# Second attention: scores and turnings of a pair's two heads interleaved on TensorE

## The chip, the cores and the metric

The kernel runs on all 8 cores of one Trainium2 chip, as one program that each core works through on its own share. The metric is the device time in microseconds of the slowest core. TensorE's clock has two levels, 1.2 and 2.4 GHz; the granted clock of a stretch is given as a share of the upper one.

## What is computed

The program is a chain of four attention layers and four feed-forward layers, with a residual sum and a layer norm after each. The change touches the second attention only (16 heads of 64 channels, rotary positions, and a bias that falls with the distance of query and key). In this kernel the sequence has 1024 positions:

```
q, k = _rope(q, c, s), _rope(k, c, s)
scores = jnp.einsum('bhqd,bhkd->bhqk', q, k) * SCALE
kb = -p * jnp.log1p(a * dist)
attn = jax.nn.softmax(scores + kb[None], axis=-1)
out = jnp.einsum('bhqk,bhkd->bhqd', attn, v)
return out.transpose(0, 2, 1, 3).reshape(Bb, Ss, H * D) @ out_w.T
```

## The kernel before

The function `l1_attention` works through the heads in 8 pairs (`hp`), and each pair in 8 turns (`n`), one for each tile of 128 queries. All five engines run their own list of instructions, in the order in which it is written; semaphores hold them together. `turn_plan` gives each turn its parts: the scores of tile `n`, the turning (transposing) of the probabilities of tile `n-2`, one job for the next pair or the output, and the values of tile `n-3`.

- **TensorE** in a turn: `scores(n)` (L1528) makes for both heads, j = 0 and 1, a 128 by 1024 block of scores, by 4 matmuls of 512 columns each, in `slots[j]`. `turned` (L1545) transposes the 128 by 1024 probabilities of both heads, 8 matmuls of 128 columns for each, in halves of 4. Then comes the job: for a lead turn (n = 0, 1, 2, 4, 5, 6) a projection of the next pair into `slots[0]` (L1361 or L1364), in turns 3 and 7 a part of the output product (L1586). Last comes `values` (L1561), 16 matmuls in two passes.
- **The turning's PSUM banks** are `t_bank = [ps_turned[0], ps_turned[1], ps_out[1], ps_turned[0]]`: head 0's first half and head 1's second half share a bank. ScalarE copies the first halves out (L1703, `t_act`), VectorE the second halves (L1644, `t_dve`). So head 0's first half waits until VectorE has copied head 1's second half of the turn before (`t_dve, 2n-1`), and head 1's second half waits until ScalarE has copied head 0's first half of this turn (`t_act, 2n`).
- **VectorE** in a turn, in this order: the sum of scores and bias with its maximum for head 0 and for head 1 (L1627, each waits for its `s_full[j]`); in turns 2, 3, 4 and 6 of a pair with a successor the low part of a rotated projection (L1418); in turns 0, 1, 2 and 4 the rotation's two products of the projection in `slots[0]` (L1373 for q, L1376 for k), whose end (`lead_free`, L1379) the next turn's scores wait for; the reciprocal of a row sum (L1615); the two copies (L1644); in turns 3 and 7 the add of an output part (L1653, `y_free`), whose end the next turn's scores wait for.
- **ScalarE** makes the exponents (L1693), copies (L1703) and the bias tables of the next pair. **GpSimd** multiplies the exponents by the reciprocals (L1494) and adds the rotation's second product to the first (L1406), after DMAs on SP's queue have moved that product across partitions.

In pair 2 VectorE has an extra operation in turns 0 to 3 (L1767), a table for the next layer. The last pair has no projections and no rotation.

Of the kernel before, what the change touches and what calls it, by code (L numbers as in the profile page):

```python
# [22 lines left out]
P = 128  # L23
# [1245 lines left out]
def l1_attention(k, tables, f1, pair):  # L1269
# [8 lines left out]
    with ExitStack() as ctx:  # L1278
        sb = lambda n, s: k.sb("l1_" + n, s, ctx=ctx)
        rope, dist, ap, w, wo = tables.rope, tables.dist, tables.ap, tables.w, tables.wo  # L1280
        with ExitStack() as c2:
            sb = lambda n, s, dt=F32: k.sb("l1_" + n, s, dt, ctx=c2)
            nbias, cols, high, low = pair.nbias, pair.cols, pair.high, pair.low
            q_rows, k_rows, v = pair.q_rows, pair.k_rows, pair.v
# [7 lines left out]
            with ExitStack() as c3:  # L1292
# [209 lines left out]
                @block.tensor  # L1502
                def _(pe):
                    for s in (*s_full, lead_full, t_full, o_full, y_full):
                        s.start(pe)

                    def body(hp, odd, plan):
                        now = hp
                        lead = any(job and job[0] == "P" for _, _, _, job, _ in plan)

                        def scores(n):

                            if n == 0 and now > 0:
                                for s in moved:
                                    pe.wait_ge(s.sem, s.at(now, MOVES - 1))
                            if n == 4 and now == 0:
                                pe.wait_ge(moved[1].sem, moved[1].at(0, MOVES - 1))
                            kind, x, back = job_before[n]
                            if kind == "Y":
                                pe.wait_ge(y_free.sem, y_free.at(hp - back, x))  # L1520
                            elif lead:
                                pe.wait_ge(lead_free.sem, lead_free.at(now, x))
                            for j in range(2):
                                pe.wait_ge(s_free[j].sem, s_free[j].at(now, n - 1))
                            for j in range(2):
                                for part in range(2):
                                    for i in range(2):
                                        mm = pe.matmul(slots[j][:, i * 512:(i + 1) * 512],  # L1528
                                                       q_rows[:, odd, j, n * P:(n + 1) * P],
                                                       k_rows[:, part, odd, j, i * 512:(i + 1) * 512],  # L1530
                                                       start=part == 0, stop=part == 1)
                                mm.then_inc(s_full[j].sem, 1)

                        def turned(n, back):

                            it = hp - back
                            for j in range(2):
                                pe.wait_ge(p_full.sem, p_full.at(it, 2 * n + j))
                                for half in range(2):
                                    free, e = (((t_dve, 2 * n - 1), (t_dve, 2 * n - 2)),  # L1540
                                               ((t_act, 2 * n - 1), (t_act, 2 * n)))[j][half]
                                    pe.wait_ge(free.sem, free.at(it, e))
                                    for c in range(4):
                                        c0 = (4 * half + c) * P
                                        mm = pe.transpose(t_bank[2 * j + half][:, c * P:(c + 1) * P],  # L1545
                                                          probs[:, ring_of(it, n), j, c0:c0 + P], k.ident[:, :])
                                    mm.then_inc(t_full.sem, 1)

                        def values(n, back):

                            it, bv, c0 = hp - back, (hp - back) % 2, (n % 4) * P
                            pe.wait_ge(t_act.sem, t_act.at(it, 2 * n + 1))
                            pe.wait_ge(t_dve.sem, t_dve.at(it, 2 * n + 1))
                            if n == 0:
                                pe.wait_ge(v_ready.sem, v_ready.at(it, 1))
                            if n % 4 == 0:
                                pe.wait_ge(o_taken.sem, o_taken.at(it, n // 4 - 1))
                            for t in range(TPB):
                                for j in range(2):

                                    mm = pe.matmul(o_bank[j * L1_D:(j + 1) * L1_D, c0:c0 + P],  # L1561
                                                   v[:, bv, t, j * L1_D:(j + 1) * L1_D],
                                                   probsT[:, n % 2, j, t * P:(t + 1) * P],
                                                   start=n % 4 == 0 and t == 0,
                                                   stop=n % 4 == 3 and t == TPB - 1, skip_group_check=True)
                            if n % 4 == 3:
                                mm.then_inc(o_full.sem, 1)

                        for n, own, t, job, v_ in plan:
                            if own:  # L1570
                                scores(n)
                            if t:
                                turned(*t)
                            if job and own:
                                pe.wait_ge(s_free[0].sem, s_free[0].at(now, n))
                            if job and job[0] == "P":
                                if job[1] == 0:
                                    pe.wait_ge(w_loaded[1 - odd], hp // 2 * 16 + 16)
                                lead_tensor(pe, 1 - odd, job[1], slots[0]).then_inc(lead_full.sem, 1)
                            elif job:  # L1580
                                x, back = job[1:]
                                it = hp - back
                                pe.wait_ge(o_taken.sem, o_taken.at(it, x))
                                pe.wait_ge(y_free.sem, y_free.at(it, x - 1))
                                for i in range(GROUP):
                                    mm = pe.matmul(slots[0][:, i * C:(i + 1) * C], oT[:, i * P:(i + 1) * P],  # L1586
                                                   wo[:, it * C:(it + 1) * C], start=True, stop=True)
                                mm.then_inc(y_full.sem, 1)
                            if v_:
                                values(*v_)  # L1590

                    turns(pe, body)
                    for g in range(NG):
                        if g == NG - 1:
                            keep_warm(pe, k.ps_turned[g % 2][:, 0:P], k.ident[:, :], k.ident[:, :], 16)
                        norm.tensor(pe, g)
# [2380 lines left out]
```

## Time and profile before

| | us |
|---|---|
| median of 3 runs (lowest, highest) | 1180.57 (1178.18, 1181.0) |
| the profiled execution | 1172.82 |
| its span, slowest core | 1171.0 |
| spans of the 8 cores | 1156.0 to 1171.0 |
| TensorE busy in the span | 1066.2 (91%) |
| VectorE, ScalarE, GpSimd busy | 799.8, 696.0, 569.8 |

The second attention runs from about 153 to 575 us of the span. In the profile PE is TensorE's matmuls and PEld its weight loads, DVE is VectorE, ACT is ScalarE, POOL is GpSimd; a q behind a name is the engine's sequencer. A row of the timeline gives the start and the length in us, the engine, the line, the operation, what it writes and reads, how many instructions are merged in the row, and in brackets how long the engine sat idle before it and what ended that. Matmuls are pipelined, so that the rows of two blocks overlap: what a block costs is the distance from its start to the next one's.

### The profile page before, as it was taken

To read this page: it belongs to the slowest core of one execution; us is meant where nothing else is said; L and a number is where in the kernel's file an instruction comes from. 1 tells how busy PE (TensorE), PEld (TensorE's weight loads), DVE (VectorE), ACT (ScalarE), POOL (GpSimd) and SP (SyncE) were. 2 spreads that over 40 slices of the span, in tenths; PEclk is the share of its full clock that TensorE was granted. 3 is DMA by queue.
4 is the path that set the end of the run, shared out by engine and by line. 5 is a ranking of instruction groups with operands and counts; after the bars stand their busy time and mean duration, and the time that the engine had idled before them with its cause. 6 is when DMAs were issued, how large, how long until landed. Compare 5 with 4: busy or idle time off the path is not lost. (4 is left out here: it accounts for less than half of the span.)

```text
span 1171.0 us, 25054 instructions; the slowest of 8 cores (1156.0 to 1171.0 us)
## 1 busy us (share of the span) xinstructions
PE 1066.2 (91%) x9740; PEld 748.1 (64%) x9740; DVE 799.8 (68%) x1683; ACT 696.0 (59%) x1345; POOL 569.8 (49%) x677
## 2 busy tenths in 40 slices
PE   5897979999999999999989888989899988997987
PEld 3677648887888888888847755665333335562457
DVE  6793567779786877866668657755778863567833
ACT  5664557868686877776457636643366663123744
POOL 6672256767676767666446316511355550242310
PEclk8799989999999999999989999999899999997999
DMA  4000135532433424240041104101511500002100
GB/s 122 2 3 1 28 79 116 162 94 64 96 80 79 96 62 114 59 101 2 1 141 43 24 1 91 30 15 31 162 42 32 199 1 8 1 8 86 39 1 5
DMA packets 46687, 67.99 MB, mean 58 GB/s; under 512 B 15530, under 2 KB 22266, under 8 KB 45930
## 3 DMA queue, kind: packets, MB, share of 16 engines
q1 hardware_dynamic: 45520, 65.72, 21.8%
q8 instruction: 78, 1.28, 0.5%
q10 hardware_dynamic: 1050, 0.68, 0.3%
q14 instruction: 39, 0.32, 0.1%
HBM read 25.09 MB, written 2.37 MB: 23 GB/s over the span
## 5 line engine op out<-in xcount | busy, mean ns | idle before, releaser
L1494 POOL TENSOR_TENSOR l_probs<-l_probs,l_row_inv 128x1024 f32<-128x1024 f32 x128 | 242.0, 1911 | 135.4 <-DVE l_row_inv L1615 135.4
L1627 DVE CUSTOM_DVE_ANT_0 l_probs<-bank,l_neg_bias 128x1024 f32<-128x1024 f32 x128 | 151.7, 1222 | 50.0 <-PE bank L1528 49.8
L1693 ACT ACTIVATE l_probs<-l_probs,l_neg_max 128x1024 f32<-128x1024 f32 x128 | 146.3, 1146 | 10.4 <-DVE l_neg_max L1627 8.7
L1528 PE MATMUL bank<-l_k_rows,l_q_rows 128*128 128x512 f32 x512 | 137.7, 411 | 10.6 <-DVEq L1379 6.9
L1703 ACT COPY l_probsT<-bank 128x512 f32<-128x512 f32 x128 | 74.7, 585 | 100.6 <-PE bank L1545 100.5
L1561 PEld LDWEIGHTS bank<-l_probsT,l_v 128*64 128x64 f32 x2048 | 110.5, 137 | 24.0 <-ACT l_probsT L1703 18.5
L1561 PE MATMUL bank<-l_probsT,l_v 128*64 128x128 f32 x2048 | 125.7, 276 | 0.0
L1545 PE MATMUL bank<-ident,l_probs 128*128 128x128 f32 x1024 | 124.5, 274 | 0.8 <-ACT l_probsT L1703 0.7
L1545 PEld LDWEIGHTS bank<-ident,l_probs 128*128 128x128 f32 x1024 | 114.3, 140 | 12.8 <-ACT l_probsT L1703 1.5
L2954 ACT ACTIVATE l_probs_T<-bank 128x512 f32<-128x512 f32 (+1 forms) x192 | 86.6, 490 | 58.9 <-PE bank L2813 57.7
L1528 PEld LDWEIGHTS bank<-l_k_rows,l_q_rows 128*128 128x128 f32 x512 | 92.4, 190 | 42.7 <-DVEq L1379 12.3
L2884 DVE TENSOR_REDUCE l_lowest<-bank 128x1 f32<-128x128 f32 (+7 forms) x128 | 92.1, 749 | 30.6 <-PE bank L2795 29.1
L1644 DVE COPY l_probsT<-bank 128x512 f32<-128x512 f32 x128 | 81.9, 680 | 2.4 <-PE bank L1545 2.4
L2791 PE MATMUL bank<-rows_k,rows_q 96*128 96x512 bf16 (+1 forms) x192 | 55.4, 344 | 12.2 <-DVE l_lowest L2884 10.9
L2717 POOL TENSOR_TENSOR rows_q<-l_low_turned,l_tile_rows 24x256 bf16<-24x256 f32 x64 | 39.1, 610 | 38.4 <-DVE l_low_turned L2902 29.6
L2748 POOL TENSOR_SCALAR_AFFINE_SELECT l_probs_T<-l_probs_T 128x128 f32<-128x128 f32 x128 | 35.3, 292 | 40.0 <-ACT l_probs_T L2954 38.2
L2813 PE MATMUL bank<-rows_q,rows_k 120*128 120x512 bf16 (+1 forms) x192 | 53.4, 336 | 1.4 <-POOL rows_q L2717 1.1
L2791 PEld LDWEIGHTS bank<-rows_k,rows_q 96*128 96x128 bf16 x192 | 15.7, 99 | 57.3 <-DVE l_lowest L2884 43.3
L3672 ACT ACTIVATE l_probs_T<-bank 128x512 f32<-128x512 f32 x64 | 37.3, 596 | 21.4 <-PE bank L3569 20.0
L2831 PE MATMUL bank<-l_probs_T,rows_v 128*32 128x128 f32 (+3 forms) x480 | 47.0, 433 | 2.3 <-POOL l_probs_T L2748 1.4
L1949 POOL TENSOR_TENSOR f1l_rot<-f1l_rot,f1l_swp 128x512 f32<-128x512 f32 x32 | 40.0, 1271 | 16.7 <-DVE f1l_swp L2265 16.7
L1615 DVE RECIPROCAL l_row_inv<-l_row_sum 128x1 f32<-128x1 f32 x128 | 20.2, 159 | 39.2 <-ACT l_probs L1693 35.1
(463 smaller groups left out, 2227.5 us busy)
## 6 DMA issues: line engine op xcount, KB each, us to landing
residual<-x_new SPq DMA_DIRECT2D x112, 64.0 KB
l_k_rows<-l_roped_high SPq DMA_DIRECT2D x56, 128.0 KB, 2.4
l_k_rows<-l_roped_low SPq DMA_DIRECT2D x56, 128.0 KB, 2.4
f_w<-in_L_w SPq DMA_DIRECT2D x2, 2304.0 KB, 12.6
f1l_v_skewed<-f1l_v SPq DMA_DIRECT2D x32, 130.0 KB, 2.4
l_q_rows<-l_roped_high SPq DMA_DIRECT2D x30, 128.0 KB, 2.4
l_q_rows<-l_roped_low SPq DMA_DIRECT2D x30, 128.0 KB, 2.4
f1w_tab<-in_F_xpos SPq DMA_DIRECT2D x2, 1024.0 KB, 6.2
```

The lines of the kernel that those rows point to most:

```text
L1494: nc.gpsimd.tensor_tensor(p, p, rinv[:, u:u + 1].broadcast_to([P, L]), ALU.mult).then_inc(p_full.sem, 1)
L1528: mm = pe.matmul(slots[j][:, i * 512:(i + 1) * 512], q_rows[:, odd, j, n * P:(n + 1) * P], k_rows[:, part, odd, j, i * 512:(i + 1) * 512], ...
L1545: mm = pe.transpose(t_bank[2 * j + half][:, c * P:(c + 1) * P], probs[:, ring_of(it, n), j, c0:c0 + P], k.ident[:, :])
L1561: mm = pe.matmul(o_bank[j * L1_D:(j + 1) * L1_D, c0:c0 + P], v[:, bv, t, j * L1_D:(j + 1) * L1_D], probsT[:, n % 2, j, t * P:(t + 1) * P], ...
L1627: nc.vector.tensor_tensor_reduce(probs[:, ring_of(now, n), j, :], slots[j][:, :], nbias[:, odd, j, c0:c0 + L], 1.0, HUGE, ALU.add, ALU.min ...
L1644: nc.vector.tensor_copy(probsT[:, x % 2, j, 512:1024], t_bank[2 * j + 1][:, :]).then_inc(t_dve.sem, 1)
L1693: nc.scalar.activation(p, p, ACT.Exp, bias=nmax[:, u:u + 1], scale=-1.0, accum_out=rsum[:, u:u + 1]).then_inc(e_full.sem, 1)
L1703: nc.scalar.copy(probsT[:, x % 2, j, 0:512], t_bank[2 * j][:, :]).then_inc(t_act.sem, 1)
L2791: mm = pe.matmul(slot[:, c0:c1], qs[0:MAX_ROW, i, j, qt * P:(qt + 1) * P], ks[0:MAX_ROW, i, j, c0:c1], start=True, stop=not causal or c1 < ...
L2813: pe.matmul(ring[bank][:, c0 - half * 512:512], ks[0:R_ROWS, i, j, kb * P:(kb + 1) * P], qs[0:R_ROWS, i, j, c0:(half + 1) * 512], start=Tr ...
L2884: v_.tensor_reduce(low[:, j, 0, qt:qt + 1], s_slot[place["scores", p, n] % 2][:, 0:seen(qt)], AX.X, ALU.min).then_inc(s_free, 1)
L2954: nc.scalar.activation(pT[:, slot_of(t - 1, n), c0:c1], ring[bank][:, c0 - half * 512:512], ACT.Exp, scale=-1.0).then_inc(e_full, 1)
```

## The change

`scores` and `turned` get the head `j` as an argument. A turn on TensorE now runs head 0's scores, head 0's turning, head 1's scores, head 1's turning, where it ran both heads' scores and then both heads' turnings. The waits that hold a turn's first scores (projections moved, `lead_free`, `y_free`) stay ahead of head 0's scores, in `scores_waits`; the wait for `s_free[1]` moves to head 1's scores. The other engines' lists stay as they are.

```diff
-                        def scores(n):
+                        def scores(n, j):
+
+                            if j == 0:
+                                scores_waits(n)
+                            pe.wait_ge(s_free[j].sem, s_free[j].at(now, n - 1))
+                            for part in range(2):
+                                for i in range(2):
+                                    mm = pe.matmul(slots[j][:, i * 512:(i + 1) * 512],
+                                                   q_rows[:, odd, j, n * P:(n + 1) * P],
+                                                   k_rows[:, part, odd, j, i * 512:(i + 1) * 512],
+                                                   start=part == 0, stop=part == 1)
+                            mm.then_inc(s_full[j].sem, 1)
+
+                        def scores_waits(n):
...
-                            for j in range(2):
-                                pe.wait_ge(s_free[j].sem, s_free[j].at(now, n - 1))
-                            for j in range(2):
-                                for part in range(2):
...
-                        def turned(n, back):
+                        def turned(n, back, j):
...
                         for n, own, t, job, v_ in plan:
-                            if own:
-                                scores(n)
-                            if t:
-                                turned(*t)
+                            for j in range(2):
+                                if own:
+                                    scores(n, j)
+                                if t:
+                                    turned(*t, j)
```

TensorE in turn 3 of a pair, before. `ident` is the identity that transposes, `l_probs` the probabilities, `bank` a PSUM bank; `turned_taken_dve` and `turned_taken_act` are `t_dve` and `t_act`, `scores_taken` is `s_free`, `lead_taken` is `lead_free`:

```order
L1528 MATMUL bank<-l_k_rows,l_q_rows 128x512 [waits l1a_scores_taken1,l1a_scores_taken0,l1a_lead_taken]
L1528 MATMUL bank<-l_k_rows,l_q_rows 128x512 x7
L1545 MATMUL bank<-ident,l_probs 128x128 [waits l1a_turned_taken_dve,l1a_probs_ready]
L1545 MATMUL bank<-ident,l_probs 128x128 x3
L1545 MATMUL bank<-ident,l_probs 128x128 [waits l1a_turned_taken_dve]
L1545 MATMUL bank<-ident,l_probs 128x128 x3
L1545 MATMUL bank<-ident,l_probs 128x128 [waits l1a_turned_taken_act,l1a_probs_ready]
L1545 MATMUL bank<-ident,l_probs 128x128 x3
L1545 MATMUL bank<-ident,l_probs 128x128 [waits l1a_turned_taken_act]
L1545 MATMUL bank<-ident,l_probs 128x128 x3
L1586 MATMUL bank<-l_wo,l_oT 128x128 [waits l1a_y_added,l1a_out_taken,l1a_scores_taken0]
```

The same turn on TensorE with the change:

```order
L1518 MATMUL bank<-l_k_rows,l_q_rows 128x512 [waits l1a_scores_taken0,l1a_lead_taken]
L1518 MATMUL bank<-l_k_rows,l_q_rows 128x512 x3
L1547 MATMUL bank<-ident,l_probs 128x128 [waits l1a_turned_taken_dve,l1a_probs_ready]
L1547 MATMUL bank<-ident,l_probs 128x128 x3
L1547 MATMUL bank<-ident,l_probs 128x128 [waits l1a_turned_taken_dve]
L1547 MATMUL bank<-ident,l_probs 128x128 x3
L1518 MATMUL bank<-l_k_rows,l_q_rows 128x512 [waits l1a_scores_taken1]
L1518 MATMUL bank<-l_k_rows,l_q_rows 128x512 x3
L1547 MATMUL bank<-ident,l_probs 128x128 [waits l1a_turned_taken_act,l1a_probs_ready]
L1547 MATMUL bank<-ident,l_probs 128x128 x3
L1547 MATMUL bank<-ident,l_probs 128x128 [waits l1a_turned_taken_act]
L1547 MATMUL bank<-ident,l_probs 128x128 x3
```

Head 0's turning, with its wait for VectorE's copies, stands four scores earlier, and head 1's scores stand behind it.

VectorE in turns 2 and 3 before, from the low part of turn 2 to the maximum of head 1 in turn 3:

```order
L1418 TENSOR_TENSOR l_roped_low<-l_rot,l_roped_high 128x512 [waits l1a_high_ready]
L1376 TENSOR_TENSOR x_new<-bank,l_rope 128x512 [waits l1a_low_ready,l1a_lead_full]
L1376 TENSOR_TENSOR l_rot<-bank,l_rope 128x512
L1615 RECIPROCAL l_row_inv<-l_row_sum 128x1 [waits l1a_rot_first,l1a_exp_done]
L1644 COPY l_probsT<-bank 128x512 [waits l1a_turned_full] x2
L1615 RECIPROCAL l_row_inv<-l_row_sum 128x1 [waits l1a_exp_done]
L1627 ISA l_probs,l_neg_max<-bank,l_neg_bias 128x1024 [waits l1a_scores_full0,l1a_turned_full]
L1627 ISA l_neg_max 128x1
L1627 ISA l_probs,l_neg_max<-bank,l_neg_bias 128x1024 [waits l1a_scores_full1,l1a_turned_full]
```

And with the change:

```order
L1418 TENSOR_TENSOR l_roped_low<-l_rot,l_roped_high 128x512 [waits l1a_high_ready]
L1376 TENSOR_TENSOR x_new<-bank,l_rope 128x512 [waits l1a_low_ready,l1a_lead_full]
L1376 TENSOR_TENSOR l_rot<-bank,l_rope 128x512
L1618 RECIPROCAL l_row_inv<-l_row_sum 128x1 [waits l1a_rot_first,l1a_exp_done]
L1647 COPY l_probsT<-bank 128x512 [waits l1a_turned_full] x2
L1618 RECIPROCAL l_row_inv<-l_row_sum 128x1 [waits l1a_exp_done]
L1630 ISA l_probs,l_neg_max<-bank,l_neg_bias 128x1024 [waits l1a_scores_full0,l1a_turned_full]
L1630 ISA l_neg_max 128x1
L1630 ISA l_probs,l_neg_max<-bank,l_neg_bias 128x1024 [waits l1a_scores_full1,l1a_turned_full]
```

Nothing moves on VectorE; only the line numbers shift. Two copies stand ahead of head 0's maximum of the next turn.

## Rows read from the trace of the kernel before

**Rows 1.** Busy us by stretch: PE, PEld, DVE, ACT, POOL, then clock, DMA, GB/s.

```profile
155.00:570.00 415.00, 406.89 (x3697) 338.95 (x3695) 317.23 (x610) 310.37 (x544) 276.30 (x178) 0.99 0.35 83
```

**Rows 2.** Waits between 155 and 570 us: total us, times, longest.

```profile
PEld bank L1528 <- issue: 8.2, 48, 0.2
```

**Rows 3.** Timeline, pair 3, turn 6: TensorE's blocks and VectorE's maxima.

```profile
353.30 2.13 PE L1528 MATMUL bank<-l_k_rows,l_q_rows 128*128 128x512 f32 x8
...
354.11 0.63 PE L1528 MATMUL bank<-l_k_rows,l_q_rows 128*128 128x512 f32 x2
...
354.73 1.23 DVE L1627 CUSTOM_DVE_ANT_0 l_probs<-bank,l_neg_bias 128x1024 f32<-128x1024 f32 x1 [0.82 <-PE bank L1528]
...
355.04 0.39 PE L1528 MATMUL bank<-l_k_rows,l_q_rows 128*128 128x512 f32 x1
...
355.27 1.93 PE L1545 MATMUL bank<-ident,l_probs 128*128 128x128 f32 x16
...
355.88 1.22 DVE L1627 CUSTOM_DVE_ANT_0 l_probs<-bank,l_neg_bias 128x1024 f32<-128x1024 f32 x1
...
357.04 1.06 PE L1364 MATMUL bank<-l_w,xT 128*128 128x128 f32 x8
```

**Rows 4.** Timeline, pair 4, end of turn 0: VectorE's copies and turn 1's scores.

```profile
372.81 1.27 DVE L1644 COPY l_probsT<-bank 128x512 f32<-128x512 f32 x2
...
373.09 2.12 PE L1528 MATMUL bank<-l_k_rows,l_q_rows 128*128 128x512 f32 x8
```

**Rows 5.** Timeline, pair 4, from turn 2 to the start of turn 5.

```profile
383.26 1.27 POOL L1406 TENSOR_TENSOR l_rot<-l_rot,residual 128x512 f32<-128x512 f32 x1
...
383.38 1.70 DVE L1418 TENSOR_TENSOR l_roped_low<-l_rot,l_roped_high 128x512 fp32r<-128x512 f32 x1
...
385.19 0.69 DVE L1376 TENSOR_TENSOR x_new<-bank,l_rope 128x512 f32<-128x512 f32 x1
...
385.80 0.68 DVE L1376 TENSOR_TENSOR l_rot<-bank,l_rope 128x512 f32<-128x512 f32 x1
...
386.59 2.12 PE L1528 MATMUL bank<-l_k_rows,l_q_rows 128*128 128x512 f32 x8 [0.28 <-DVEq L1379]
...
386.71 1.27 DVE L1644 COPY l_probsT<-bank 128x512 f32<-128x512 f32 x2
...
391.58 1.28 POOL L1406 TENSOR_TENSOR l_rot<-l_rot,residual 128x512 f32<-128x512 f32 x1 [0.97 <-DMA residual<-x_new]
...
393.23 2.11 PE L1528 MATMUL bank<-l_k_rows,l_q_rows 128*128 128x512 f32 x8
...
399.80 1.43 PE L1528 MATMUL bank<-l_k_rows,l_q_rows 128*128 128x512 f32 x5
```

**Rows 6.** Timeline, pair 2, turn 3, to the scores of turn 4.

```profile
279.48 2.11 PE L1528 MATMUL bank<-l_k_rows,l_q_rows 128*128 128x512 f32 x8 [0.73 <-DVEq L1379]
...
283.26 1.21 DVE L1627 CUSTOM_DVE_ANT_0 l_probs<-bank,l_neg_bias 128x1024 f32<-128x1024 f32 x1
...
284.40 0.68 DVE L1418 TENSOR_TENSOR l_roped_low<-l_rot,l_roped_high 128x512 fp32r<-128x512 f32 x1
...
286.99 1.20 PE L1528 MATMUL bank<-l_k_rows,l_q_rows 128*128 128x512 f32 x4 [0.54 <-DVE x_tok L1653]
```

**Rows 7.** Timeline, pair 3, end of turn 7: the output add and the next scores.

```profile
365.13 0.16 DVE L1615 RECIPROCAL l_row_inv<-l_row_sum 128x1 f32<-128x1 f32 x1 [0.22 <-ACT l_probs L1693]
365.21 0.67 DVE L1653 TENSOR_TENSOR x_tok<-x_tok,bank 128x512 f32<-128x512 f32 x1
...
366.52 2.11 PE L1528 MATMUL bank<-l_k_rows,l_q_rows 128*128 128x512 f32 x8
```

**Rows 8.** Timeline, pair 0, turn 2: low part, GpSimd's add, the next scores.

```profile
170.46 0.85 DVE L1418 TENSOR_TENSOR l_roped_low<-l_rot,l_roped_high 128x512 fp32r<-128x512 f32 x1
...
170.72 1.72 POOL L1406 TENSOR_TENSOR l_rot<-l_rot,residual 128x512 f32<-128x512 f32 x1
...
172.94 1.43 PE L1528 MATMUL bank<-l_k_rows,l_q_rows 128*128 128x512 f32 x5 [1.44 <-DVEq L1379]
```

More of the change, by code:

```diff
@@ L1522, in scores @@
                                 pe.wait_ge(lead_free.sem, lead_free.at(now, x))
-                            for j in range(2):
-                                pe.wait_ge(s_free[j].sem, s_free[j].at(now, n - 1))
-                            for j in range(2):
-                                for part in range(2):
[L1527 to L1532, printed above, removed]
@@ L1534, in turned @@
-                        def turned(n, back):
-                            it = hp - back
[L1537 to L1547, printed above, removed]
+                        def turned(n, back, j):
+                            it = hp - back
+                            pe.wait_ge(p_full.sem, p_full.at(it, 2 * n + j))
+                            for half in range(2):
+                                free, e = (((t_dve, 2 * n - 1), (t_dve, 2 * n - 2)),
+                                           ((t_act, 2 * n - 1), (t_act, 2 * n)))[j][half]
+                                pe.wait_ge(free.sem, free.at(it, e))
+                                for c in range(4):
+                                    c0 = (4 * half + c) * P
+                                    mm = pe.transpose(t_bank[2 * j + half][:, c * P:(c + 1) * P],
+                                                      probs[:, ring_of(it, n), j, c0:c0 + P], k.ident[:, :])
+                                mm.then_inc(t_full.sem, 1)
```

## The prediction

> **What bounds the kernel now.** I went from the stage to the turn. The busy times of the stage come first [rows 1]: between 155 and 570 us TensorE is busy 406.9 of 415.0 us at a granted clock of 0.99; VectorE has 317, ScalarE 310, GpSimd 276 us. So the stage is as long as TensorE's list of work, and a new order has 8.1 us of idle time to win back at most. The waits [rows 2] and the timeline [rows 3 to 8] come second and third. What a new order can do is make TensorE wait where it doesn't now. I write S for the start of a turn's scores and count turns n = 0 to 7 in head pairs 0 to 7; the turns of pairs 1, 3, 4, 5 and 6 repeat to a few hundredths, so one of each kind stands in the rows.
>
> In a turn [rows 3] TensorE starts the scores at S = 353.30 and the turnings at 355.27 (8 scores: 1.97), and the next work at 357.04 (16 turnings: 1.77, so 0.11 each). The fourth score starts at 354.11; the row of two ends its second one 0.63 later, a single one lasts 0.39, so the fifth starts 0.24 after the fourth, at S+1.05. VectorE starts the maximum of head 0 at 354.73 = S+1.43, which is 0.62 after the fourth score's start, and that of head 1 at 355.88 = S+2.58: not when the scores are there, but when VectorE is through with head 0.
>
> VectorE is the engine to watch. In turns 0, 1, 2 and 4 it also does a rotation (L1373 or L1376), and only then copies the turned probabilities out of PSUM. Those copies end in the *next* turn: 372.81+1.27 = 374.08 against S = 373.09, that is S+0.99, after turn 0 [rows 4] (turn 1 alike), and 386.71+1.27 = 387.98 against 386.59, S+1.39, after turn 2 [rows 5]. The first turning needs the bank that the last copy empties (`t_dve, 2n-1`). In the old order it comes at S+1.97, so the wait has always been over.
>
> **The change part by part.** *Instructions.* None is added or removed; each turn has 8 scores and 16 turnings as before. Score to turning costs 0.23 between starts, which is a score's own step ((355.04-354.11)/4 = 0.23), and turning to the next matmul 0.11, a turning's own step [rows 3]. I price the one extra change of each kind at 0. The row of before nearest to a dearer one is the 0.17 us that weight loads sit idle at the start of scores, 48 times in 8.2 us [rows 2], but there the work before is the value matmuls, with 64 columns; the turnings have the scores' own 128 by 128 shape. On the other side an extra change could hide a turning's step and give back its 0.11. Both ends stay for the rivals.
>
> *Head 1's scores come later.* Its block starts after 8 turnings, at S+1.05+8x0.11 = S+1.92; its fourth score at S+1.92+3x0.23 = S+2.62; its maximum can start 0.62 later, S+3.24. That is 0.66 later than S+2.58, in every turn. VectorE's list behind it (low part, rotation, copies, output add, all in order) moves by 0.66 wherever nothing else holds it. ScalarE copies head 0's bank earlier and head 1's at the old time, so its exponents stay; GpSimd's products are wanted two turns later and have that time. The wait of head 1's second turning on ScalarE's copy gets a block of scores ahead of it and can only shrink.
>
> *The first turning comes 0.92 earlier* (S+1.05 for S+1.97) and now meets VectorE's copies. From the end of a VectorE instruction to the matmul that it releases takes 0.11 (385.80+0.68 = 386.48, scores at 386.59 [rows 5]); a turning needs its weight load too, so I take 0.07 for the signal and 0.11 for the load. Behind the waiting turning, on the same in-order queue, stand head 1's scores and the rest of the turn.
>
> Now the turns of a regular pair (1, 3, 4, 5, 6):
> - Turn 0: nothing. The copies of turn 7 are done long before, and the rotation waits for its own matmul, which keeps its time.
> - Turn 1: the bank is free at S+0.99; first turning at S+1.17 instead of S+1.05: **+0.12** on TensorE.
> - Turn 2: the same 0.12, but hidden. This turn ends when the rotation does: the low part starts at 383.38, takes 1.70 beside GpSimd's L1406 (383.26 to 384.53) and so ends at 385.08, and the next scores wait for the rotation's end at 386.48 (0.28 of idle) [rows 5]. With 0.78 of delay it starts at 384.16, still inside L1406, and ends behind it as now: **0**.
> - Turn 3: the bank is free at S+1.39; first turning at S+1.57, **+0.51** for all behind it. Head 1's maximum starts at S+3.24+0.51 = S+3.75. The trace of before has this very turn: in pair 2, where an extra table scaling holds VectorE up, the maximum starts at 283.26 = S+3.78, the low part at 284.40, and the scores of turn 4 at 286.99 = S+7.51, held by the output add (L1653) [rows 6]. Regular turn 3 lasts 393.23-386.59 = 6.64 [rows 5]. So 7.48 for 6.64: **+0.84**, the 0.51 inside it.
> - Turn 4: no wait in front. Head 1's maximum leaves VectorE at S+3.24+1.15 = S+4.39 (355.88-354.73 = 1.15 apart [rows 3]). The low part alone takes 0.68 [rows 6] and ends at S+5.07; the rotation follows 0.11 later and takes 1.29 (385.08 to 385.19, then to 386.48 [rows 5]), the next scores 0.11 after that, at S+6.58; now they start at 399.80-393.23 = S+6.57: **0**. But the copies, which start 0.23 after the rotation's end (S+6.47) and last 1.27, end at S+7.97, next S+1.39.
> - Turn 5: so its first turning waits as in turn 3: **+0.51**. Nothing of VectorE's is due at its end.
> - Turn 6: 0. Turn 7: the reciprocal ahead of the output add idles 0.22 now, so of the 0.66 the add (365.21, 0.67 long) moves by 0.44 and ends at 366.32; with 0.11 for the signal the next scores could start at 366.43, and start at 366.52 [rows 7]: 0, with 0.1 to spare.
>
> A regular pair pays 0.12+0.84+0.51 = 1.47; five pay 7.4. Pair 2, whose turns 2 and 3 VectorE already sets, pays 0.12 in turn 1 and, its rotation of turn 4 moving less, about 0.3 in turn 5 (an estimate between 0 and the 0.51 of a regular one): 0.4. Pair 0 is started cold: in turn 2 the low part, now at 170.46, would come 0.66 later, at 171.12, into L1406 (from 170.72, 1.27 long) and end about 0.55 after it (as 385.08 against 384.53 [rows 5]), at 172.54; the rotation 0.11 later takes 1.29, and the scores follow 0.11 later, at 174.05 instead of 172.94 [rows 8]: 1.1, and with its turns 3 and 5 about 1.4. Pair 7 has no rotation: 0. Sum **9.2 us**, all inside this stage, on every core alike.
>
> The profiled execution took 1172.82 us (span 1171.0), so it would take 1182.0. It is 7.8 us under the median of the runs, 1180.57; the sum is set on the median: **1189.8 us**, 0.8% slower.
>
> **The rivals.** *A. GpSimd gets in first (1196).* In turn 3 L1406 starts at 391.58 = S+4.99 [rows 5], and my low part starts at S+3.75+1.14 = S+4.89. If the turning's wait costs 0.1 more than I priced, the low part finds L1406 running and ends 0.55 after it, at S+4.99+1.28+0.55 = S+6.82 instead of S+5.57: 1.25 more in five pairs, 6.2 us. For it: the margin is a tenth. Against: in pair 2 the low part came first from nearly the same place, S+4.92, and took 0.68 [rows 6]. The Trainium skill ("SBUF — State Buffer", Who interferes with whom) says that a VectorE operation with two SBUF inputs and a GpSimd one that reads SBUF block each other in full, the first to issue winning; the 1.70 against 0.68 of the same operation agrees, and by that rule the order of those two starts decides between 1190 and 1196.
>
> *B. The extra changes cost (1200).* If each of the some 62 turns pays the 0.17 of a start of scores, 10.5 us come on top. Against it: the shape, above.
>
> *C. TensorE itself gets faster (1176).* If each of the two extra changes in a turn lets a turning's step (0.11) run under a score, 62 x 0.22 = 13.6 us come back and the sum is -4.4; it decides from 9.2/62 = 0.15 a turn, and with one of the two alone the sum is +2.4. For it: weight loads are busy 339 of 415 us only [rows 1], so there is room. Against: both changes already cost exactly one step of the block before [rows 3], so nothing is left to hide. The Trainium skill ("Perfetto Trace Analysis", Identifying the Most-Contended Engine) judges TensorE's headroom by that weight load share and not by matmul busy time; by it the stage would have a sixth to spare, which is where C would draw its gain.
>
> *D. The copies are not late (1184).* If the turning's wait costs nothing (VectorE's copies seen as done sooner than I read), turn 3 still pays the 0.66 of the add (some 0.6), and pair 0 its 1.1: about 4 us.
>
> **How the numbers follow.** Forecast 0.54, A 0.22, B 0.08, C 0.08, D 0.08. About 0.3%, 3.5 us, is what a measurement of this kernel tells from no change. C goes half to faster and half to within, and most of D, at 4 us, lies at the bound: 0.05 of it within. So faster 0.04, same 0.09, slower 0.87. The range reaches from just under D, 1183.5, to B's end, 1200.
>
> **What would show it.** In the profile after: TensorE rows with an idle time released by the copies (VectorE L1647) ahead of the first turning in turns 1, 3 and 5, of 0.1 to 0.5 us; head 1's maximum at S+3.24 in quiet turns; turn 3 at 7.4 to 7.6 us and waiting for the output add; turns 0, 4, 6, 7 at their old length; the last pair unchanged. A turn 3 of 8.7 says A. Quiet turns longer by 0.1 to 0.2 say B, shorter C. If turn 5 keeps its length and turn 3 shows only 0.6, D.

## The result and the profile after

The changed kernel takes **1191.8 us** (median of 4 runs, 1190.0 to 1192.8) where the kernel before took 1179.4 beside it (4 runs, 1177.9 to 1181.0): a ratio of **1.010, 95% interval 1.008 to 1.013**. It is 1% slower. The profiled execution took 1191.07 us, its slowest core 7 a span of 1189.3. In the experiments further down some cores ran at a granted clock of about 0.90 to 0.95 through other stages, in the kernel before too, so that whole times scatter (its medians beside them: 1211.9, 1221.9 and 1210.7 us) and the experiments are read by lengths inside the second attention, which repeat.

The second attention, from the start of the first turn's scores to the start of the last turn's, grew from 414.06 us (median of the eight cores, 413.2 to 415.6) to 425.18 (423.1 to 430.1). That is 11.1 us more, where the time grew by 12.4. The two are not parts of one sum: the time is the slowest core's, and the profiled executions also differ outside the stage (the first scores start at 149.3 us in the median core, before at 146.5). TensorE's busy time in the window of [rows 1], here on core 7 (clock 0.98; columns as there):

```profile
155.00:570.00 415.00, 398.31 (x3571) 327.10 (x3572) 304.24 (x587) 299.48 (x529) 269.47 (x173) 0.98 0.34 83
```

8.1 us of idle time have become 16.7. Where they sit, the waits of the same window say (engine, line, who is waited for: total us, times, longest). Before, on core 6, two of them read:

```profile
PE bank L1528 <- DVE x_tok L1653: 0.5, 1, 0.5
PE bank L1545 <- ACT l_probsT L1703: 0.3, 1, 0.3
```

After, on core 7:

```profile
PEld bank L1518 <- issue: 8.3, 47, 0.4
PE bank L1518 <- DVEq L1379: 7.4, 8, 2.8
...
PE bank L1547 <- ACT l_probsT L1706: 5.1, 2, 3.1
...
PE bank L1547 <- DVE l_probsT L1647: 2.0, 6, 0.3
PE bank L1518 <- DVE x_tok L1656: 1.8, 6, 0.3
```

The first row is that of [rows 2], nearly unchanged: the starts of scores cost what they did. New are the turnings (L1547) that wait for VectorE's copies. Grown are the scores' waits for the output add (six instead of one) and the turnings' for ScalarE, by one long wait that belongs to pair 1 (below). The timeline of turn 3 of pair 4, which answers to [rows 5], S = 395.90:

```profile
395.90 1.21 PE L1518 MATMUL bank<-l_k_rows,l_q_rows 128*128 128x512 f32 x4 [0.16 <-DVEq L1379]
...
396.02 1.27 DVE L1647 COPY l_probsT<-bank 128x512 f32<-128x512 f32 x2
...
397.43 1.06 PE L1547 MATMUL bank<-ident,l_probs 128*128 128x128 f32 x8 [0.32 <-DVE l_probsT L1647]
...
398.25 1.17 PE L1518 MATMUL bank<-l_k_rows,l_q_rows 128*128 128x512 f32 x4
...
399.64 1.23 DVE L1630 CUSTOM_DVE_ANT_0 l_probs<-bank,l_neg_bias 128x1024 f32<-128x1024 f32 x1 [1.07 <-PE bank L1518]
...
400.79 0.69 DVE L1418 TENSOR_TENSOR l_roped_low<-l_rot,l_roped_high 128x512 fp32r<-128x512 f32 x1
400.85 1.77 POOL L1406 TENSOR_TENSOR l_rot<-l_rot,residual 128x512 f32<-128x512 f32 x1 [0.92 <-DMA residual<-x_new]
...
402.66 0.67 DVE L1656 TENSOR_TENSOR x_tok<-x_tok,bank 128x512 f32<-128x512 f32 x1
...
403.38 1.21 PE L1518 MATMUL bank<-l_k_rows,l_q_rows 128*128 128x512 f32 x4 [0.30 <-DVE x_tok L1656]
```

The copies end at S+1.39, the first turning starts at S+1.53 instead of S+1.05, head 1's maximum at S+3.74, the low part at S+4.89, 0.06 ahead of GpSimd's add at S+4.95, and the next scores wait for the output add until S+7.48. Turn 4 (S = 403.38) and the start of turn 5:

```profile
406.61 1.22 DVE L1630 CUSTOM_DVE_ANT_0 l_probs<-bank,l_neg_bias 128x1024 f32<-128x1024 f32 x1 [0.56 <-PE bank L1518]
...
407.76 0.69 DVE L1418 TENSOR_TENSOR l_roped_low<-l_rot,l_roped_high 128x512 fp32r<-128x512 f32 x1
408.36 0.68 DVE L1376 TENSOR_TENSOR x_new<-bank,l_rope 128x512 f32<-128x512 f32 x1
...
409.87 1.27 DVE L1647 COPY l_probsT<-bank 128x512 f32<-128x512 f32 x2
...
409.95 1.20 PE L1518 MATMUL bank<-l_k_rows,l_q_rows 128*128 128x512 f32 x4
```

The maximum is at S+3.23; the rotation follows the low part without a gap; the copies end at 411.14, 1.19 after the start of turn 5 at 409.95. Turn lengths of pair 4 (medians of the eight cores, us), and the lengths of the pairs:

| | 0 | 1 | 2 | 3 | 4 | 5 | 6 | 7 |
|---|---|---|---|---|---|---|---|---|
| turns of pair 4, before | 6.57 | 6.57 | 6.92 | 6.64 | 6.57 | 6.61 | 6.61 | 6.61 |
| turns of pair 4, after | 6.56 | 6.69 | 6.93 | 7.48 | 6.56 | 6.92 | 6.60 | 6.58 |
| pairs, before | 52.86 | 53.12 | 54.47 | 53.12 | 53.13 | 53.13 | 53.13 | |
| pairs, after | 55.75 | 55.48 | 54.82 | 54.33 | 54.33 | 54.33 | 54.32 | |

Pairs 0 and 1 lose more than the regular 1.20. **Pair 0**, core 1, turns 2 and 3 and a stretch inside turn 3 (columns as in [rows 1]; times from the span's start):

```profile
163.78:171.09 7.31, 4.88 (x27) 3.44 (x27) 5.33 (x9) 7.15 (x13) 4.98 (x3) 1.00 0.20 47
171.09:178.43 7.34, 7.34 (x56) 6.07 (x56) 5.13 (x11) 4.69 (x9) 5.02 (x3) 0.77 0.42 99
171.50:175.00 3.50, 3.50 (x14) 2.78 (x13) 2.28 (x5) 2.06 (x4) 3.50 (x2) 0.51 0.68 160
```

The same two turns on core 1 of the kernel before:

```profile
156.25:162.43 6.18, 4.74 (x27) 3.48 (x27) 4.67 (x9) 5.81 (x11) 5.42 (x3) 1.00 0.24 59
162.43:168.44 6.01, 5.92 (x57) 4.94 (x57) 5.80 (x12) 6.01 (x12) 4.89 (x3) 1.00 0.53 128
```

Turn 2 is 1.13 longer and turn 3 another 1.33. In turn 3 the granted clock falls to 0.51 (the 1.2 GHz level) for 3.5 us. What lies ahead of that fall:

```profile
167.76 1.27 POOL L1406 TENSOR_TENSOR l_rot<-l_rot,residual 128x512 f32<-128x512 f32 x1
...
168.14 1.44 DVE L1418 TENSOR_TENSOR l_roped_low<-l_rot,l_roped_high 128x512 fp32r<-128x512 f32 x1
...
171.09 1.70 PE L1518 MATMUL bank<-l_k_rows,l_q_rows 128*128 128x512 f32 x4 [2.43 <-DVEq L1379]
```

The low part comes into GpSimd's add, as forecast, and TensorE waits 2.43 us for the rotation where it waited 1.44. Six cores have this fall in turn 3. On cores 4 and 7 it comes within turn 2 instead. That turn takes 8.18 there, and turn 3, at the full clock, 6.22. Core 4, its turn 3 and the stretch of the fall:

```profile
164.78:171.01 6.23, 5.89 (x57) 4.83 (x57) 5.10 (x11) 5.33 (x10) 4.92 (x3) 1.00 0.51 118
...
156.90:160.40 3.50, 3.50 (x14) 2.96 (x13) 1.23 (x2) 3.00 (x6) 3.50 (x2) 0.51 0.32 75
```

So of the 1.33 us that turn 3 loses, some 1.1 (7.33 in the median less 6.22) come with the clock. What makes it fall is not shown. The wait alone does not decide it: in e4 (below) the same turn follows waits of 2.25 to 2.31 us on all eight cores, and the clock falls in it on six of them. Core 7's turn 4, 10.44 us long, goes the way of pair 1 below: its moves land late (GpSimd waits 2.85), a turning waits 2.03 for ScalarE's copy, and the clock falls to 0.51 behind it; why they land late there is open.

**Pair 1**, turn 2, lasts 6.9 to 14.4 us on the eight cores (before: 6.9 to 8.6). On core 7, whose span is the longest, it lasts 11.65, from 221.33. SyncE's queue ahead of it, and then the turn's own rows:

```profile
204.62 0.58 SPq L1788 DMA_DIRECT2D f_mask<-in_F_mask  x1
...
214.38 0.62 SPq L1471 DMA_DIRECT2D l_w<-in_L_qkv  x1
215.04 7.87 SPq L1386 DMA_DIRECT2D residual<-x_new  x8
```

```profile
223.18 1.29 POOL L1406 TENSOR_TENSOR l_rot<-l_rot,residual 128x512 f32<-128x512 f32 x1 [4.91 <-DMA residual<-x_new]
...
224.51 0.62 ACT L1413 CAST l_roped_high<-l_rot 128x512 fp32r<-128x512 f32 x1 [3.41 <-POOL l_rot L1406]
...
227.39 1.04 ACT L1706 COPY l_probsT<-bank 128x512 f32<-128x512 f32 x2
...
228.00 0.96 PE L1547 MATMUL bank<-ident,l_probs 128*128 128x128 f32 x4 [3.10 <-ACT l_probsT L1706]
```

Ahead of the rotation's moves SyncE issues eleven loads in 10.4 us, ten of them weights and tables of later stages. The moves land late, GpSimd waits 4.91 us for them, ScalarE's high part waits for GpSimd, its copy of the turned probabilities stands behind that, and the turning behind the copy. Behind that wait of 3.10 us the granted clock falls once more (core 7):

```profile
228.20:231.60 3.40, 3.40 (x16) 1.90 (x16) 0.89 (x2) 3.40 (x7) 1.65 (x2) 0.50 0.62 144
```

It falls in this turn on the three cores where the turn is longest (14.40, 10.94 and 11.65 us) and on none of the others, which take 8.3 at most. Late issue is not the main part of the delay: only cores 0 and 7 issue the moves late, by 0.9 and 1.5 us, and on the other six GpSimd's add still starts 10.9 to 14.4 us after the pair's start (10.1 to 10.2 on all eight in e8 below).

### The profile page after: what moved, and what is told of

It is laid out like the page before. It is cut to its first block and busy times, and to the rows that moved or that the text cites. A ratio compares the mean times of both kernels' runs of the same rounds, so it can differ in the third digit from the quotient of the medians.

```text
span 1189.3 us, 25047 instructions; the slowest of 8 cores (1171.2 to 1189.3 us)
## 1 busy us (share of the span) xinstructions
PE 1077.9 (91%) x9740; PEld 751.8 (63%) x9740; DVE 799.9 (67%) x1683; ACT 694.9 (58%) x1345; POOL 571.8 (48%) x677
## 3 DMA queue, kind: packets, MB, share of 16 engines
q8 instruction: 78, 1.28, 0.5%
## 5 line engine op out<-in xcount | busy, mean ns | idle before, releaser
L1630 DVE CUSTOM_DVE_ANT_0 l_probs<-bank,l_neg_bias 128x1024 f32<-128x1024 f32 x128 | 156.4, 1223 | 88.8 <-PE bank L1518 87.3
L1518 PE MATMUL bank<-l_k_rows,l_q_rows 128*128 128x512 f32 x512 | 154.7, 426 | 11.9 <-DVEq L1379 7.4
L1696 ACT ACTIVATE l_probs<-l_probs,l_neg_max 128x1024 f32<-128x1024 f32 x128 | 146.4, 1147 | 10.9 <-DVE l_neg_max L1630 9.1
L1547 PE MATMUL bank<-ident,l_probs 128*128 128x128 f32 x1024 | 134.8, 275 | 8.6 <-ACT l_probsT L1706 5.8
L1547 PEld LDWEIGHTS bank<-ident,l_probs 128*128 128x128 f32 x1024 | 118.2, 141 | 32.4 <-issue 12.3
L1518 PEld LDWEIGHTS bank<-l_k_rows,l_q_rows 128*128 128x128 f32 x512 | 88.9, 193 | 37.9 <-DVEq L1379 11.1
L3734 DVE TENSOR_REDUCE l_lowest<-bank 128x1 f32<-128x1024 f32 x32 | 38.3, 1214 | 11.6 <-PE bank L3557 11.5
```

The lines of the kernel that those rows point to most:

```text
L1518: mm = pe.matmul(slots[j][:, i * 512:(i + 1) * 512], q_rows[:, odd, j, n * P:(n + 1) * P], k_rows[:, part, odd, j, i * 512:(i + 1) * 512], ...
L1630: nc.vector.tensor_tensor_reduce(probs[:, ring_of(now, n), j, :], slots[j][:, :], nbias[:, odd, j, c0:c0 + L], 1.0, HUGE, ALU.add, ALU.min ...
L1696: nc.scalar.activation(p, p, ACT.Exp, bias=nmax[:, u:u + 1], scale=-1.0, accum_out=rsum[:, u:u + 1]).then_inc(e_full.sem, 1)
```

## The experiments

Lengths are medians of the eight cores, and a regular pair is 3 to 6. Two theories stand against each other: **the bank** (the first turning meets VectorE's last copies, and head 1's maximum is late behind it) and **the changes** (going from scores to turnings and back twice costs in itself).

**e7, the wait alone**, on the kernel before: the old order, with head 1's scores held until the last copies are done.

```diff
                                 for i in range(4):
...
+                                if j and t:
+                                    pe.wait_ge(t_dve.sem, t_dve.at(hp - t[1], 2 * t[0] - 1))
```

> The kernel before, old order, with one wait more: TensorE waits for VectorE's last copy of the turn before ahead of head 1's scores, where the changed kernel's first turning waits for it. Head 1's scores and the turnings keep their places. If the early wait alone costs, turns 1 and 5 go from 6.58 to 6.7, turn 3 from 6.64 to about 7.1, a regular pair from 53.1 to 53.8, the time up by some 4 us. If only head 1's late scores cost, nothing changes.

A regular pair 53.86 for 53.13, so +0.73; turns 1, 3 and 5 at 6.71, 7.14 and 6.74 (+0.14, +0.50, +0.13), and the others within 0.01. Turn 3 of pair 4 on core 7:

```profile
378.74 1.27 DVE L1646 COPY l_probsT<-bank 128x512 f32<-128x512 f32 x2
...
380.06 1.19 PE L1530 MATMUL bank<-l_k_rows,l_q_rows 128*128 128x512 f32 x4 [0.24 <-DVE l_probsT L1646]
...
381.47 1.22 DVE L1629 CUSTOM_DVE_ANT_0 l_probs<-bank,l_neg_bias 128x1024 f32<-128x1024 f32 x1 [0.19 <-PE bank L1530]
```

Without any interleaving the wait makes 0.73 of the 1.20. In pair 0, whose length scatters from core to core (52.1 to 53.2 before), turns 3 to 5 are 0.22, 0.26 and 0.14 longer, turn 2 is not, and the clock does not fall in turn 3: the wait alone is not pair 0's main loss.

**e11, the new order only in turns 0, 4, 6 and 7**, the old one in 1, 2, 3 and 5.

```diff
-                            for j in range(2):
-                                if own:
+                            if own and n in (1, 2, 3, 5):
+                                for j in range(2):
...
```

> The changed kernel with the old order in turns 1, 2, 3 and 5, and the new one only in turns 0, 4, 6 and 7 (and in the tail), where VectorE's copies are done in time and no low part is late. If the loss is in the waits of those four turns, a regular pair lasts 53.0 to 53.1 and pair 0 about 52.9, as before, and the second attention about 414 to 415 us. If interleaving itself costs (more changes between scores and turnings), a regular pair keeps half of its 1.2 us of loss or more.

A regular pair takes 53.04, 0.09 less than before, and pair 0 52.81. Four turns with two more changes each lose nothing and gain some 0.02 a turn: the changes theory falls. Pair 1's turn 2 is up to 14.6 us here too, so that delay is not tied to the order in the turn that it hits. The stage comes to 415.78 (413.3 to 420.4).

**e1, ScalarE's two first halves share a bank**, so that the first turning needs ScalarE's copy, long done, and not VectorE's last.

```diff
-                t_bank = [k.ps_turned[0], k.ps_turned[1], k.ps_out[1], k.ps_turned[0]]
+                t_bank = [k.ps_turned[0], k.ps_turned[1], k.ps_turned[0], k.ps_out[1]]
...
-                                free, e = (((t_dve, 2 * n - 1), (t_dve, 2 * n - 2)),
-                                           ((t_act, 2 * n - 1), (t_act, 2 * n)))[j][half]
+                                free, e = (((t_act, 2 * n - 1), (t_dve, 2 * n - 2)),
+                                           ((t_act, 2 * n), (t_dve, 2 * n - 1)))[j][half]
```

> The changed kernel with another sharing of PSUM banks: both first halves (ScalarE's copies) share one bank, each second half (VectorE's copies) has its own, so that the first turning of a turn no longer waits for VectorE's last copy of the turn before. Nothing else differs. If the early wait for that copy is a term of the loss (turns 1, 3 and 5 of a pair now last 6.69, 7.48 and 6.92 us), turn 1 goes to 6.57, turn 5 to 6.60, and turn 3 to about 6.97, since head 1's late maximum still pushes the output add; a regular pair goes from 54.3 to about 53.4, the time to about 1187. If the loss lies in the extra changes between scores and turnings, or in the first pairs' transfers alone, the turns and the time stay as in the changed kernel, 1192.

Turns 1 and 5 are cured (6.57, 6.59), but turns 2, 3 and 4 take 7.00, 7.51 and 6.97, and a regular pair 54.38: no gain. Turn 3 of pair 4, core 3 (S = 385.44):

```profile
386.47 1.04 PE L1547 MATMUL bank<-ident,l_probs 128*128 128x128 f32 x8
...
388.44 0.58 ACT L1706 COPY l_probsT<-bank 128x512 f32<-128x512 f32 x1
...
389.17 1.06 PE L1547 MATMUL bank<-ident,l_probs 128*128 128x128 f32 x8 [0.72 <-ACT l_probsT L1706]
```

The first turning is free at S+1.03; head 1's now waits for the copy that empties its bank, which ScalarE reaches at S+3.00 behind its bias tables. The wait changed its engine.

**e2, e1 with VectorE's output add moved ahead of its copies.**

```diff
+                            if own and job and job[0] == "Y":
...
+                                nc.vector.tensor_tensor(x_, x_, slots[0][:, 0:512], ALU.add).then_inc(y_free.sem, 1)
```

> As e1_bank, and in turns 3 and 7 VectorE does the output add before the two copies of turned probabilities. If the rest of turn 3's loss is head 1's late maximum reaching the next scores through the output add, turn 3 goes from 6.97 to 6.6, a regular pair to about 53.1 as before the change, and the time to about 1185, with only the first two pairs' loss left. If something else lengthens turn 3, it stays at 6.97.

In the regular pairs turn for turn e1's lengths (turn 3 at 7.51, a pair 54.39). With ScalarE in the way the add holds nobody.

**e3 and e4, the low part put between the two maxima**, e3 on e1, e4 on the kernel before.

```diff
+                                    if j == 0 and hp < PAIRS - 1 and n in low_at:
+                                        lead_low(dve, hp + 1, low_at[n])
...
-                            if own and hp < PAIRS - 1 and n in low_at:
-                                lead_low(dve, hp + 1, low_at[n])
```

> As e1_bank, and VectorE does the low part (turns 2, 3, 4, 6) between the maxima of head 0 and head 1, where the new order leaves it idle for 0.6 us, instead of after both. The low part of turn 2 then runs ahead of GpSimd's add (S+3.59) and no longer waits for it: turn 2 from 6.92 to 6.58, turn 3 to 6.6; a regular pair about 52.7, below the 53.1 of the kernel before. Time about 1180 if the first pairs keep their loss of some 4 us, 1177 if not.

> The kernel before (old order on TensorE) with the low part between the two maxima. In the old order there is no idle gap there, head 1's maximum starts 0.6 later as in the new order, but no turning waits. Turn 2 goes from 6.92 to 6.58, turn 3 stays at 6.6: a regular pair 52.7, time about 1177. If it equals e3_bank_lowgap, the interleaving itself is worth nothing; if the interleaving is needed to hide the low part, this one is slower than that by some us.

e3 stays at 54.39, e4 is 0.67 a pair worse than before (53.80, turn 3 at 7.62). Turn 3 of pair 4 in e4, core 3:

```profile
384.09 3.74 POOL L1494 TENSOR_TENSOR l_probs<-l_probs,l_row_inv 128x1024 f32<-128x1024 f32 x2 [1.59 <-DVE l_row_inv L1615]
...
386.38 2.00 DVE L1418 TENSOR_TENSOR l_roped_low<-l_rot,l_roped_high 128x512 fp32r<-128x512 f32 x1
```

The gap between the maxima lies inside GpSimd's products, and the low part takes 2.00 us there for 0.69 elsewhere.

**e5, the halves exchanged between the engines**: VectorE copies head 0's first half and head 1's second, each from a bank of its own use, ScalarE the two in the middle.

```diff
-                t_bank = [k.ps_turned[0], k.ps_turned[1], k.ps_out[1], k.ps_turned[0]]
+                t_bank = [k.ps_turned[1], k.ps_turned[0], k.ps_out[1], k.ps_turned[0]]
...
-                                free, e = (((t_dve, 2 * n - 1), (t_dve, 2 * n - 2)),
+                                free, e = (((t_dve, 2 * n - 2), (t_dve, 2 * n - 1)),
```

**e6, e5 with the output add ahead of the copies**, as in e2.

> The changed kernel with head 0's two halves swapped between the engines that copy them out: VectorE copies head 0's first half, out of a bank of its own, ScalarE its second half, out of the bank that it shares with head 1's second half. The first turning of a turn then waits only for VectorE's first copy of the turn before, and the wait for the last one stands four turnings (0.44 us) later. In e1_bank the wait on VectorE was gone, but ScalarE's late copies (turns 2 to 4) held the third four turnings at S+3.25 to 3.73; here they have till the last four. If the wait for VectorE's last copy is the loss: turn 1 6.57, turn 5 6.60, turn 3 about 7.0 to 7.1 (head 1's late maximum and the output add), turn 2 still 6.93, turn 4 6.57: a regular pair about 53.5 for 54.3. If the waits just pass from engine to engine whatever the banks, it stays near 54.3.

> As e5_halves, and VectorE adds the output part of turns 3 and 7 ahead of its two copies. If what is left in turn 3 is head 1's late maximum reaching the next scores through the output add, turn 3 goes to 6.6 to 6.9 (the upper end if TensorE still waits there for ScalarE), and a regular pair to 53.1 to 53.3, the kernel before's 53.1. If the add is not what holds it, turn 3 stays above 7.0.

In e5 turns 1 and 5 are back at 6.57 and 6.59, turn 3 at 6.99, and regular pairs lie between 53.37 and 53.79 (turn 2 scatters from core to core, 6.56 to 7.68, why is open); in e6 between 53.03 and 53.24, which is the kernel before (its turns 2 and 3, 6.57 and 7.02, share out differently what was 6.92 and 6.64). Turn 3 of pair 4 of e6, core 3 (S = 379.01):

```profile
380.06 1.05 PE L1547 MATMUL bank<-ident,l_probs 128*128 128x128 f32 x8
...
382.26 1.22 DVE L1630 CUSTOM_DVE_ANT_0 l_probs<-bank,l_neg_bias 128x1024 f32<-128x1024 f32 x1 [0.58 <-PE bank L1518]
...
384.25 0.69 DVE L1647 TENSOR_TENSOR x_tok<-x_tok,bank 128x512 f32<-128x512 f32 x1
```

The first turning is at S+1.05 and head 1's maximum at S+3.25, both as if nothing waited, and the output add no longer stands last. So the two terms, wait and late add, are the regular pair's whole loss. Pair 0 stays at 55.63 (turns 2 and 3 at 7.31 each): there the late maximum is enough, with the fall of the clock behind it.

**e8 and e9, seven of the ten loads for later stages moved** from pair 0 to the last rotation's pair, e8 on the changed kernel, e9 on the kernel before.

```diff
                         if hp == 0:
                             f1.load(sp)
+                        if hp == PAIRS - 2:
+                            f1.first.load_rest(sp)
                             k.load_heads(sp, "L2_qkv")
...
-        self.first.load(sp)
+        self.first.load_tab(sp)
```

> The changed kernel with the next layer's weights (all but its table and mask) and the third attention's projection weights loaded in the last pair but one instead of at the end of pair 0. If these loads hold up pair 1's first rotation (turn 2 of pair 1 lasts 6.93 to 14.4 on the eight cores with the change, 6.93 to 8.56 before it), that turn falls to 6.93 to 7.5 on all cores and the slowest core's time by 3 to 5 us, to about 1187. If the late transfers have another source, the spread over the cores stays.

> The kernel before with the weights of the next layers loaded in the last pair but one. With the change that took pair 1's turn 2 from up to 14.4 to 6.93 us on all cores; before it that turn lasts up to 8.6 on three cores, so those gain up to 1.6 us and the others nothing: second attention 413 to 414 us on all cores, time the same or 1 us less. If the late loads hurt the next stage instead, the time rises by some us.

Pair 1's turn 2 takes 6.9 us on all eight cores in both. e8's pair 1 is a regular one (54.30), its stage 423.3 us (422.4 to 424.2) for 425.18 (up to 430.1); e9's stage is 413.53 for 414.06. In e8, core 6, SyncE is free 6 us before it is wanted, and GpSimd's add starts 4.67 us after the first move is issued, without a wait, for 8.14 (215.04 to 223.18) on core 7 above:

```profile
202.59 0.43 SPq L1471 DMA_DIRECT2D l_w<-in_L_qkv  x1
209.18 9.10 SPq L1386 DMA_DIRECT2D residual<-x_new  x8
...
213.85 1.28 POOL L1406 TENSOR_TENSOR l_rot<-l_rot,residual 128x512 f32<-128x512 f32 x1
```

**e10, e6 and e8 together**, and **e12, the kernel before with the output add first and the loads moved**; the edits are those shown.

> The changed order with all three cures: head 0's halves swapped between the copying engines, the output add ahead of the copies, the weights loaded later. If the three terms (wait for the last copy, late maximum through the output add, late first rotation of pair 1) are all there is beside pair 0, pair 1 goes to about 53.3, the regular pairs stay at 53.0 to 53.2, and the second attention lasts about 416.5 us, 2.5 above the kernel before, all of it in pair 0, where TensorE waits longer and its clock falls.

> The kernel before with the output add ahead of the copies and the weights loaded later. Turn 3 from 6.64 to 6.58, pair 1's turn 2 at 6.92 on all cores: second attention about 413 us, time 0 to 1.5 us below the kernel before. If the copies, now behind the add, come late for the values, turn 3 or 4 grows instead.

e10: pair 1 and pairs 3 to 6 at 53.01 to 53.15, the stage 415.94; the rest of the loss is pair 0's, 55.53. e12: the stage 413.09 us (412.7 to 413.8), 1.0 less than before; turn 3 keeps 6.65, and the output add gives only pair 2 something (54.00 for 54.47).

By whole times none of these is faster than the kernel before with an interval that says so: e4 0.988 (0.975 to 1.001), e5 1.007 (0.997 to 1.017), e6 1.017 (0.994 to 1.039), e7 1.006 (0.995 to 1.017), e10 0.992 (0.971 to 1.013), and e12, the shortest stage, even 1.012 (1.008 to 1.017); for the others no interval is on record. e12's lost time lies outside the stage that it shortens, on four cores with a mean granted clock of 0.92 (spans of 1193.1 to 1197.1 us); its other four, at 0.96 to 0.97, take 1158.6 to 1169.4, within the 1156.0 to 1171.0 of the kernel before.

## Why the prediction came out as it did

- **Turn 1**, +0.12 forecast, measured +0.12 (the 0.18 for signal and load was an assumption; in turn 3 they take 0.14, from 397.29 to 397.43); **turn 2** hidden, +0.01; **turn 3** 7.48 forecast, 7.48 measured, 7.48 or 7.49 in pairs 3 to 6 on every core; **turns 0, 4, 6, 7** 0.01 to 0.03 shorter. Head 1's maximum was put at S+3.24 in quiet turns and S+3.75 in turn 3; it is at 3.23 and 3.74. That turn 3 is 7.48 and not longer hangs on a margin of 0.06 us (rival A).
- **Turn 5 was mis-sized**: +0.51 forecast, +0.31 measured. The step that failed is "the rotation follows 0.11 later" in turn 4. That 0.11 was read from turn 2 (385.08 to 385.19), where the rotation waits for the low part just ahead of it: `lead_vector` waits for `low_ready.at(it, x - 2)`, in turn 2 the low part of the same turn, in turn 4 that of turn 3, long done. So in turn 4 the rotation starts at 408.36, while the low part's row still runs to 408.45, and the copies end at S+1.19, not S+1.39. With it the regular pair costs 1.20, not 1.47.
- **Pair 2**: 0.4 forecast, 0.35 measured, by luck: its turn 5 grows by 0.31 as in a regular pair, and not by less because its rotation moves less, as the estimate had it. **Pair 7**: its turns keep their length (5.70 us, before 5.71).
- **Pair 0 was mis-sized**: 1.4 forecast, 2.9 measured. Turn 2 costs the 1.1 of the forecast. Missed was the granted clock: turns 3 and 5 together were put at 0.3, and turn 3 alone cost 1.3, of which 1.1 came with the fall to half the clock. Turn 4, put at nothing, cost 0.3.
- **Pair 1 was missed**: forecast as a regular pair, 1.47, measured 2.36 in the median and 8.1 on the worst core. The step that failed is "on every core alike", with pair 1 counted as a turn-for-turn repeat of the regular ones. That holds on core 6, whose rows were read; in the same trace turn 2 of pair 1 takes 7.9 to 8.6 us on three other cores. The loads that share SyncE's queue make the cores unlike, and the time is that of the slowest core. e8 and e9 show the cause of the delay. It is longer than before in part because the clock falls in that turn on three cores, which no core shows before. Why the moves land later there is open: e11, with the old order in that turn, has delays as long.
- **The sum**: 4 x 1.20 for pairs 3 to 6, 2.36, 0.35 and 2.89 make 10.4, against 9.2; an overestimate in turn 5 partly made up for pairs 0 and 1. Medians of pairs don't add up exactly: the stage's own grew by 11.1, the time by 12.4. That the time came out 2.0 us above the forecast (1191.8 for 1189.8) is in part luck, as these errors have opposite signs.
- **The rivals.** A did not happen in turn 3, by 0.06 us; the low part took 0.69 and GpSimd's add 1.77 instead of 1.28. In pair 0 the add came first, and the low part took 1.44. The rule of the Trainium skill ("SBUF — State Buffer", Who interferes with whom), that the first to issue holds the other off until it is done, agrees with both: the low part ends 0.55 after the add in pair 0 (0.69 alone), the add 1.14 after the low part in turn 3 (1.28 alone), so that all but 0.14 us of the one held off comes after the other. B and C fall by e11 (-0.09 a pair) and by the quiet turns. C put its gain at 0.22 a turn; a tenth of that came. The weight load share as a measure of headroom, which the Trainium skill ("Perfetto Trace Analysis", Identifying the Most-Contended Engine) names beside the share of peak arithmetic, stood for C: the sixth or more that it leaves (339 of 415 us busy) was not to be had by this order. D falls by turn 5 and by e7.

## What to carry to other kernels

Before a consumer is moved ahead on an in-order engine, look up when the bank that it writes comes free, turn by turn: here it came free 0.99 to 1.39 us after the turn's start, harmless at S+1.97 and a stall at S+1.05. Giving the bank to another engine's copy only helps if that copy is early too (e1 passed the wait on, e5 removed it). And a delay that is small in the regular case should be followed into the odd ones, the first pair and the pair that shares a queue with large loads: there it cost two to two and a half times as much in the median core, and more on the slowest.

## What the runs showed of the hardware

- In pair 0 the granted clock fell to 0.51 for some 3.5 us in the turn after a TensorE wait of 2.43 us; after the 1.44 us of the kernel before it stayed at 1.00. The fall cost 1.1 us, about as much as the added wait. In e4 waits of 2.25 to 2.31 us were followed by a fall in the next turn on six cores and by none on two.
- The same VectorE operation (two 128x512 operands in SBUF) took 0.69 us alone, 1.44 us when it started 0.38 after a GpSimd add, and 2.00 us inside a GpSimd product, while the maximum (PSUM and SBUF) kept its 1.2 us beside the same products.
- Two more changes a turn between scores and turnings cost TensorE nothing here: quiet turns with them are 0.01 to 0.03 us shorter.
